# A graph-attention kernel: new warm-up matmuls, and a new order of the helper engines' work on the last tiles

**Profiler page.** The page is one execution under the profiler, slowest core; times in us unless marked ns, Lnnn a source line. Parts: engine busy times, 40 slices in busy tenths (PEclk is TensorE's granted clock), DMA queues, the critical chain, the costliest instruction groups (busy, mean ns, idle before and its releaser), DMA issues.

```text
span 108.6 us, 1452 instructions; the slowest of 8 cores (107.6 to 108.6 us)
## 1 busy us (share of the span) xinstructions
PE 100.5 (93%) x460; PEld 82.0 (76%) x460; DVE 85.9 (79%) x247; ACT 58.5 (54%) x116; POOL 29.7 (27%) x47
## 2 busy tenths in 40 slices
PE   5998999999999999999999999999999999999700
PEld 5956888886889888898888888888888888875200
DVE  0349981193697999999999999999999699988870
ACT  4223375699422024832824356862696683988770
POOL 3000038979993300000000400000210112550750
PEclk9999999999999999999999999999999999999997
DMA  2869999999960000000000000000000000207055
GB/s 69 208 232 332 290 326 305 335 300 318 248 244 11 3 0 0 6 0 0 0 3 0 0 0 0 0 0 0 3 6 0 0 0 0 97 0 290 0 188 199
DMA packets 6102, 10.89 MB, mean 100 GB/s; under 512 B 592, under 2 KB 976, under 8 KB 6096
## 3 DMA queue, kind: packets, MB, share of 16 engines
q1 hardware_dynamic: 5952, 10.55, 30.9%
q10 hardware_dynamic: 144, 0.26, 0.7%
HBM read 8.72 MB, written 2.10 MB: 100 GB/s over the span
## 4 chain that ended last, share of the span: by engine, by line
PE 67%; DMA 10%; SPq 8%; ACT 5%; DVE 4%; POOL 2%; issue 1%; POOLq 1%
DMA stage<-xT 10%; PE gram L305 7%; PE ring L288 7%; PE ring L289 7%; PE ring L328 7%; PE ring L327 7%; PE ring L290 7%; PE ring L329 7%; PE ring L270 3%; PE ring L271 3%; PE ring L272 3%; ACT zT L460 3%; SPq L227 2%; PE ring L340 2%; POOL rstd L1125 1%
## 5 line engine op out<-in xcount | busy, mean ns | idle before, releaser
L460 ACT ACTIVATE zT<-ring 128x512 fp32r<-128x512 f32 x18 | 10.4, 598 | 15.7 <-PE ring L290 13.6
L1125 POOL TENSOR_TENSOR rstd<-var_e,minus_half 128x1 f32<-128x1 f32 x16 | 8.6, 544 | 34.0 <-DVE var_e L884 33.8
L682 DVE TENSOR_TENSOR zT<-ring,zT 128x512 fp32r<-128x512 f32 x18 | 12.1, 688 | 5.3 <-ACT zT L460 5.1
L327 PE MATMUL ring<-lang_hi,hT_hi 128*128 128x512 f32 x32 | 12.4, 389 | 0.0
L328 PE MATMUL ring<-lang_lo,hT_hi 128*128 128x512 f32 x32 | 12.4, 389 | 0.0
L329 PE MATMUL ring<-lang_hi,hT_lo 128*128 128x512 f32 x32 | 12.4, 389 | 0.0
L728 DVE TENSOR_TENSOR S<-gram,turned 32x128 f32<-32x128 f32 x32 | 9.2, 287 | 1.0
L1119 POOL TENSOR_TENSOR scale<-sq_max,minus_half 128x4 f32<-128x4 f32 x2 | 2.1, 1072 | 25.2 <-DVE sq_max L768 25.2
L455 ACT ACTIVATE hT_hi<-stage 128x512 fp32r<-128x512 f32 x8 | 5.1, 634 | 7.3 <-DMA stage<-xT 7.3
L305 PEld LDWEIGHTS gram<-zT 128*128 128x128 f32 x64 | 8.1, 191 | 0.9 <-DVE zT L682 0.7
L305 PE MATMUL gram<-zT 128*128 128x256 f32 x64 | 8.4, 284 | 0.3 <-DVE zT L682 0.3
(11 more groups left out here) (139 smaller groups left out, 262.2 us busy)
## 6 DMA issues: line engine op xcount, KB each, us to landing
stage<-xT SPq DMA_DIRECT2D x8, 256.0 KB, 7.7
stage<-x SPq DMA_DIRECT2D x2, 1024.0 KB, 10.9
out<-stage SPq DMA_DIRECT2D x7, 256.0 KB, 2.2
stage<-w_gravT SPq DMA_DIRECT2D x4, 256.0 KB, 7.8
stage<-w_v SPq DMA_DIRECT2D x4, 256.0 KB, 7.6
stage<-w_oT SPq DMA_DIRECT2D x4, 256.0 KB, 7.6
stage<-w_langT SPq DMA_DIRECT2D x3, 256.0 KB, 6.1
stage<-w_langT SPq DMA_DIRECT2D x2, 128.0 KB, 3.3
```

What stands on the lines that cost most here:

```text
L327: pe.matmul(fill_bank(n), hT_hi[b][:, c, sl], M_hi[:, c, :], start=c == 0, stop=False)
L460: act.activation(dst, fill_bank(n), ACT.Copy).then_inc(taken_hi, 1)
L682: dve.tensor_tensor(lo, fill_bank(n), hi.bitcast(fp32), ALU.subtract).then_inc(taken_lo, 1)
L1125: pool.tensor_tensor(rstd[n][:, sl], var_e[n][:, sl], minus_half[:, 0:1], ALU.pow)\
```

**Timings so far.**

| | us |
|---|---|
| timed runs (2): lowest, median, highest | 111.51, 117.58, 123.66 |
| the profiled execution's own time | 110.69 |
| its span on the slowest core | 108.6 (all cores 107.6 to 108.6) |
| TensorE matmul busy | 100.5 (93%) |
| VectorE busy | 85.9 (79%) |
| ScalarE busy | 58.5 (54%) |
| GpSimd busy | 29.7 (27%) |

**Reference program.**

```python
z_l = einsum('bnd,ed->bne', h, W_lang);  z_g = einsum('bnd,ed->bne', h, W_grav)
v   = einsum('bnd,ed->bne', h, W_V)
zn  = z_l / max(norm(z_l), EPS)
A_l = max(einsum('bnd,bmd->bnm', zn, zn), 0) * not_eye
d2  = max(sq + swapaxes(sq) - 2 * einsum('bnd,bmd->bnm', z_g, z_g), 0)   # sq = sum(z_g * z_g)
A_g = exp(-d2 / (2 * sigma * sigma)) * not_eye
K   = w_l * row_stochastic(A_l * adj) + (1 - w_l) * row_stochastic(A_g * adj)
gnn = einsum('bne,de->bnd', einsum('bnm,bmd->bnd', K, v), W_O)
x   = layernorm(h + gnn)
out = layernorm(x + einsum('bnf,nm->bmf', x, adj * adj) + bias)
```

**Change tried.** The warm-up on zeros is now 5 plain fp32 matmuls of 128 columns, four that each fill one half of the output rows with 64 columns (two column groups, by turns), and six on rounded zeros (`zero_r`), three of 128 and three of 64 columns. The zeros of the warm-up are set by a memset a quarter as large, with the rest of KT set later, and GpSimd makes `zero_r`. On TensorE `attend(4)` and `mix(2)` change places, and `mix(3)` goes behind `y_fill(6)`. On ScalarE, VectorE and GpSimd the steps of the attention and of the two norms stand in another order. `STORED_BY_ACT` is written out; tile 6 is still stored by ScalarE's queue.

```diff
@@ -14,7 +14,7 @@
 DC = DIM // PART
 SQUARE = 32
 QUADRANTS = PART // SQUARE
-WARM_UP = 8
+WARM_UP = 5
 SMALL_COLS = 2 * NODES + 2
 EPS = 1e-8
 LN_EPS = 1e-5
@@ -26,7 +26,6 @@
 
 OUT_ON_DVE = (2, 3, 7)
 OUT_ON_ACT = tuple(t for t in range(TILES) if t not in OUT_ON_DVE)
-STORED_BY_ACT = (6,)
 WHOLE_TILES = (6, 7)
 
 LANG_STEPS = ("TURN_A TURN_B SUM_1 SUM_2 SUM_3 SUM_4 SUM_5 SUM_6 SUM_7 SUM WHOLE_A WHOLE DIAG SQ SQ_MAX POSITIVE TURNED "
@@ -87,6 +86,7 @@
         KT_hi = [sb(f"KT_hi{b}", [PART, TPB, PART], fp32r) for b in range(NB)]
         KT_lo = [sb(f"KT_lo{b}", [PART, TPB, PART], fp32r) for b in range(NB)]
         W1 = sb("W1", [PART, PART])
+        zero_r = sb("zero_r", [PART, PART], fp32r)
         W1_hi = sb("W1_hi", [PART, TILES, PART], fp32r)
         W1_lo = sb("W1_lo", [PART, TILES, PART], fp32r)
         W1_whole = sb("W1_whole", [PART, len(WHOLE_TILES), PART])
@@ -188,7 +188,7 @@
         HT0_LO = (2, 5, 7, 9)
         GRAV_LO = (3, 10, 11, 12)
         NEG_C_DONE, SCALARS_DONE = 2, 4
-        POOL_CONSTANTS, MASK_DONE, W1_DONE = 3, 6, 8
+        POOL_CONSTANTS, MASK_DONE, W1_DONE = 5, 8, 10
 
         def z_number(b, w, j):
             return b * Z_FILLS + w * DC + j
@@ -252,9 +252,7 @@
             sp.dma_start(bias_b[:, :], bias.to_broadcast([PART, DIM])).then_inc(bias_loaded, 16)
             sp.wait_ge(split_lo_pool, DC)
             sp.dma_start(x_in[1][:, :, :], x_blk[1]).then_inc(x_loaded[1], 16)
-            for t in range(TILES):
-                if t in STORED_BY_ACT:
-                    continue
+            for t in (0, 1, 2, 3, 4, 5, 7):
                 if t in OUT_ON_DVE:
                     sp.wait_ge(out_ready_dve, OUT_ON_DVE.index(t) + 1)
                 else:
@@ -401,6 +399,12 @@
             pe.wait_ge(pool_setup, 1)
             for n in range(WARM_UP):
                 pe.matmul(ring[0][:, 0:PART], KT[:, 0, :], KT[:, 0, :], start=True, stop=True)
+            for g in (0, 1, 0, 1):
+                rows = slice(g * NODES, (g + 1) * NODES)
+                pe.matmul(ring[0][rows, 0:NODES], KT[:, 0, rows], KT[:, 0, rows], start=True, stop=True)
+            pe.wait_ge(pool_setup, 2)
+            for cols in (PART, PART, PART, NODES, NODES, NODES):
+                pe.matmul(ring[0][:, 0:cols], zero_r[:, :], zero_r[:, 0:cols], start=True, stop=True)
 
             first_z()
             z_fill(0, GRAV, 0)
@@ -435,11 +439,11 @@
             mix(0)
             y_fill(5)
             mix(1)
+            attend(4)
             mix(2)
-            attend(4)
             attend(5)
+            y_fill(6)
             mix(3)
-            y_fill(6)
             y_fill(7)
             attend(6)
             attend(7)
@@ -613,37 +617,37 @@
             take_y(1)
             h1_high(0)
             take_y(2)
-            w1_high(0)
             kt_squares(1)
             seed_x(2)
+            h1_high(1)
             kt_high(1)
-            h1_high(1)
             take_y(3)
+            w1_high(0)
             w1_high(1)
             seed_x(3)
             h1_high(2)
+            take_y(4)
             w1_high(2)
-            take_y(4)
             seed_x(4)
             h1_high(3)
-            w1_high(3)
             take_y(5)
             seed_x(5)
             out_tile_norm(0)
+            w1_high(3)
             h1_high(4)
             h1_high(5)
+            out_tile_norm(1)
             w1_high(4)
-            seed_x(6)
             w1_high(5)
             take_y(6)
+            seed_x(6)
             seed_x(7)
             seed_bias(4)
-            out_tile_norm(1)
             take_y(7)
             seed_bias(5)
             seed_bias(6)
+            h1_high(6)
             seed_bias(7)
-            h1_high(6)
             w1_high(6)
             h1_high(7)
             w1_high(7)
@@ -1013,81 +1017,81 @@
             negate_mean(0, 0)
             guard_variance(0, 0)
             turn_weights(1)
-            kt_squares(1)
+            residual_sums(1)
             h1_low(0)
+            mean_variance(0, 1)
             take_y(2)
-            residual_sums(1)
-            w1_low(0)
-            mean_variance(0, 1)
             negate_mean(0, 1)
             guard_variance(0, 1)
-            kt_low(1)
+            kt_squares(1)
             h1_low(1)
+            residual_sums(2)
+            mean_variance(0, 2)
             take_y(3)
-            residual_sums(2)
-            w1_low(1)
-            mean_variance(0, 2)
             negate_mean(0, 2)
             guard_variance(0, 2)
+            w1_low(0)
+            kt_low(1)
+            h1_low(2)
             residual_sums(3)
-            h1_low(2)
+            take_y(4)
             mean_variance(0, 3)
+            w1_low(1)
+            negate_mean(0, 3)
+            mix_sums(0)
+            guard_variance(0, 3)
+            mean_variance(1, 0)
+            guard_variance(1, 0)
+            h1_low(3)
+            negate_mean(1, 0)
             w1_low(2)
-            negate_mean(0, 3)
-            take_y(4)
-            guard_variance(0, 3)
-            mix_sums(0)
-            h1_low(3)
-            w1_low(3)
-            mean_variance(1, 0)
             take_y(5)
             mix_sums(1)
-            guard_variance(1, 0)
-            negate_mean(1, 0)
             residual_sums(4)
+            mean_variance(1, 1)
+            mean_variance(0, 4)
             residual_sums(5)
-            mean_variance(0, 4)
+            guard_variance(1, 1)
+            negate_mean(0, 4)
             mean_variance(0, 5)
-            negate_mean(0, 4)
+            guard_variance(0, 4)
+            negate_mean(1, 1)
             negate_mean(0, 5)
-            guard_variance(0, 4)
             guard_variance(0, 5)
-            mean_variance(1, 1)
             mix_sums(2)
+            w1_low(3)
             h1_low(4)
             h1_low(5)
-            guard_variance(1, 1)
+            mean_variance(1, 2)
             w1_low(4)
-            negate_mean(1, 1)
-            mean_variance(1, 2)
+            guard_variance(1, 2)
             mix_sums(3)
-            w1_low(5)
-            guard_variance(1, 2)
             mean_variance(1, 3)
             guard_variance(1, 3)
             out_tile_norm(2)
+            w1_low(5)
             out_tile_norm(3)
             residual_sums(6)
             mean_variance(0, 6)
+            negate_mean(0, 6)
+            guard_variance(0, 6)
             residual_sums(7)
-            guard_variance(0, 6)
-            negate_mean(0, 6)
             mix_sums(4)
             mean_variance(0, 7)
             mean_variance(1, 4)
+            negate_mean(0, 7)
             guard_variance(0, 7)
-            negate_mean(0, 7)
+            guard_variance(1, 4)
             mix_sums(5)
-            guard_variance(1, 4)
             negate_mean(1, 4)
             mean_variance(1, 5)
             guard_variance(1, 5)
+            mix_sums(6)
             negate_mean(1, 5)
-            mix_sums(6)
             mean_variance(1, 6)
             guard_variance(1, 6)
+            negate_mean(1, 6)
             mix_sums(7)
-            negate_mean(1, 6)
             mean_variance(1, 7)
             guard_variance(1, 7)
             out_tile_norm(7)
@@ -1132,7 +1136,10 @@
                 pool.wait_ge(ln_step[1], t + 1)
                 pool.tensor_tensor(shift[:, sl], neg_m[1][:, sl], rstd[1][:, sl], ALU.mult).then_inc(shifted, 1)
 
-            pool.memset(KT[:, :, :], 0.0).then_inc(pool_setup, 1)
+            pool.memset(KT[:, 0, :], 0.0).then_inc(pool_setup, 1)
+            pool.wait_ge(pool_setup, 1)
+            pool.tensor_tensor(zero_r[:, :], KT[:, 0, :], KT[:, 0, :], ALU.add).then_inc(pool_setup, 1)
+            pool.memset(KT[:, 1:TPB, :], 0.0).then_inc(pool_setup, 1)
             pool.memset(W1[:, :], 0.0).then_inc(pool_setup, 1)
             pool.memset(minus_half[:, :], -0.5).then_inc(pool_setup, 1)
             masks_and_mix_weights()
@@ -1153,13 +1160,13 @@
             inverse_deviation(0, 0)
             inverse_deviation(0, 1)
             inverse_deviation(0, 2)
-            inverse_deviation(0, 3)
             inverse_deviation(1, 0)
             out_shift(0)
+            inverse_deviation(0, 3)
+            inverse_deviation(1, 1)
             inverse_deviation(0, 4)
+            out_shift(1)
             inverse_deviation(0, 5)
-            inverse_deviation(1, 1)
-            out_shift(1)
             inverse_deviation(1, 2)
             inverse_deviation(1, 3)
             inverse_deviation(0, 6)
```

**Predicted.** The prediction took TensorE to bound the kernel from about 8.6 to 97.4 us. Head 0, middle +0.1 and tail -0.1 us summed to 0 within half a microsecond: 111.0 us, range 109.9 to 112.4 us.

**Effect.** The kernel now needs 1.4% more time.

| | before | after |
|---|---|---|
| median of the timed runs | 111.23 us (10 runs) | 112.56 us (11 runs) |
| ratio to the kernel before, 95% interval | 1 | 1.0135 (1.0097 to 1.0174) |
| the profiled execution's own time | 110.69 us | 112.56 us |
| its spans on the eight cores | 107.6 to 108.6 us | 108.2 (core 5), the others 109.4 to 110.2 us |
| TensorE matmul busy (the page's core: 3 before, 2 after) | 100.5 us | 103.1 us |

The account below looks back on a forecast made before the run.

Parts of the forecast that it names:

- The tail: After about 97.4 us: the end hangs on tile 7, whose steps stay the same; mix_sums(6) leaves VectorE earlier; -0.1 us.
- The middle: About 8.6 to 97.4 us: same matmuls reordered, 0 to 0.5 us of new waiting at mix(2) and mix(3); +0.1 us.
- The head: Up to 8.58 us: warm-up starts and ends sooner, but the 0.69 us wait for grav_lo absorbs any shift; 0 us.
- The rival: Block 0's z matmuls at 1.2 GHz past 8.6 us, late W1_lo stalling mix(2), mix(3): about 113.5 us; over 2% slower: 0.08.

**Why the prediction was wrong.**

**The main cause.** The warm-up's six last matmuls, on rounded zeros and only 128 or 64 columns wide, left TensorE at 1.2 GHz on seven of eight cores until 9.1 to 10.6 us, where all eight had been at 2.4 GHz by 7.2 us at the latest. Put into the old kernel alone, the new warm-up gave a ratio of 1.0144 (1.0099 to 1.0189); the whole change had 1.0135, on another set of runs. With those six replaced by three plain matmuls of 128 columns, for the same time and with all else of the change kept, the ratio was 1.0030 (0.9995 to 1.0064).

**The tail was forecast right.** The prediction put it at -0.1 us: it held that the end hangs on tile 7, whose steps stay in place, and that tile 6's earlier variance is worth 0.1 us at most. Tile 6's variance did come 0.6 us sooner. The last output tile begins 7.85 us after attend(6) against 7.91 before: 0.06 us. One step between was not as forecast: mix(6) was to come 0.6 us sooner too, and came 0.2 us sooner.

**The middle was forecast nearly right.** The prediction allowed 0 to 0.5 us of new waiting for the late low parts of the scaled adjacency, and counted 0.1 us. TensorE is busy without a gap from 12 to 97 us, and from the first grav step to attend(6) the cores take 88.0 to 88.1 us, against 88.0 to 89.1 before. No new waiting came, and on the slowest core this stretch even became 0.56 us shorter, in part because a later TensorE no longer waits there for zT. The new order alone, with the old warm-up, left the typical core where it was (110.77 against 110.74 us) and had a ratio of 1.0047 (1.0011 to 1.0082), most of which comes from one core in each of three runs of ten; why those cores were late stays open.

**The head is the step that failed.** The prediction set it to 0: the z steps end in a wait of 0.69 us for the first grav weights, and "a clock that rises later has the same 0.69 us of slack". The slack is real, but was not compared with what a late clock costs. Twelve matmuls of 512 columns stand between the warm-up and that wait. At 0.43 instead of 0.23 us they take 12 x 0.20 = 2.4 us more, if the clock is low for all of them. On the slowest cores they took 5.26 us after and 3.14 us before, 2.12 us more. The prediction also had the warm-up end 0.2 to 0.5 us sooner. It began 0.32 us sooner, but its narrow matmuls are no shorter than wide ones (six in 1.31 us), and the first real matmul starts at 5.36 us instead of 4.75, 0.61 us later. So the first grav step moved by 0.61 + 2.12 - 0.69 = 2.04 us, from 8.58 us (slowest core before) to 10.62 us (slowest core after), and attend(6) from 96.8 us on the mean core to 98.4 us on the mean late one. Moreover that wait of 0.7 to 0.8 us stands in TensorE's waits on only two of the eight cores before. The rows for this were at hand: the first real matmuls before already ran partly at 0.43 us, and on core 5 until 7.2 us. That the clock would stay low under this warm-up could not be read from them; that it would cost more than the slack, if it did, could.

**The rival was named, with too small a chance.** The prediction's strongest way to the other side was this weaker warm-up, at 113.5 us; it gave slower by over 2% a chance of 0.08. The measured median, 112.56 us, lies between its point of 111.0 and that rival, just above the upper end of its range (112.4 us). Of the rival's two parts, a clock that stays low past 8.6 us and a wait of mix(2) and mix(3) for the late scaled adjacency, the first came and the second did not. The prediction blamed 64 columns and rounded operands alike. The runs say which: column groups of 64 did no harm when kept beside plain matmuls (ratio 1.0030); rounded operands did none when fed in 512 columns (none of 56 cores late, ratio 1.0037); plain operands in 32 columns did harm (20 of 32 cores late, ratio 1.0161). Here a core is called late when its span is 112.0 us or more, which none of the 232 spans of the kernel before is on those chips.

**What was measured of the cause, and what is argued.** Shown is that with narrow matmuls, each behind a weight load, in the last 1.2 to 1.7 us ahead of the real work the rise comes late on most cores, and that with three plain ones of 128 columns or three rounded ones of 512 in 1.3 to 1.45 us it does not. The reading that fits all six runs is that the harmful matmuls stream columns for only part of the 0.21 us between two of them, and the harmless ones for the whole; it is argued, and what the chip looks at was not measured. Which cores escape differs from run to run. The eight profiles show a pattern in it: of the 32 cores of the four kernels that end their warm-up narrow, nine had the clock up by 4.9 us, while the warm-up still ran, and 23 only from 8.8 to 10.7 us on; none rose in between. All 32 cores of the other four rose between 4.4 and 7.4 us. (These moments are estimates from the starts of single matmuls.) The Trainium skill, page "TensorE: Matmul & The Clock Gate", section "What's actually happening", says that the array's clock is low until activity releases it, and that the point of release depends on when the first matmul falls in a window that runs free. The trace agrees with both as far as it goes: within one execution one core was released by 4.3 us and seven between 9.1 and 10.6 us, under the same program. That the window's phase is what sets them apart, no run here shows. The same section says that after a first stretch of any matmuls everything runs at 2.4 GHz. Here the measurement decides otherwise: on the slowest core TensorE was busy from 0.99 us with one gap of 0.23 us, and was still at 1.2 GHz at 10 us.

**A second, smaller part.** In every kernel with the new warm-up the closing wait of the store queue for TensorE's sequencer is 0.5 us on all eight cores, with the old one 0.2 us. In the waits of the queue, before and then after (total, times and longest, in us):

```profile
SPq L46 <- PEq L46: 0.2, 1, 0.2
```

```profile
SPq L45 <- PEq L45: 0.5, 1, 0.5
```

From the end of the last output tile to the end of the span it is 2.8 to 2.9 us on all cores with the new warm-up made harmless by plain matmuls, and 2.5 us on all cores with the new order and the old warm-up. This fits what the two harmless warm-ups still cost on the median core: 111.14 us with the plain ones and 110.90 us with the wide ones, against 110.74 and 110.66 us of the kernel before. It was not forecast, and its cause stays open.

**What to carry to other kernels.**

A warm-up has to be judged by its last matmuls and not only by its length or by having no gap. Here plain fp32 ones of 128 columns and rounded ones of 512, right up to the first real matmul, were harmless; rounded ones of 128 and 64 columns and plain ones of 32 were not. Where between these the limit lies was not measured. Making them narrower saved no time either. Price a late clock before calling it hidden: count the matmuls ahead of the first wait that bounds the head, times the difference of their spacings (here 12 x 0.20 us), and set it against that wait (0.69 us). In a kernel on several cores the slowest counts, so a rise that comes late on some cores and not on others is paid in nearly every run: 65 of 88 cores of the changed kernel had spans over 109.0 us, and in each of the compared runs the slowest core was at 110.0 us or more.

**What the runs showed of the hardware.**

- The granted clock of a stretch stays 1.00 while matmuls run at half speed in the head (5.3 to 10.3 us, slowest core after); only their spacing (0.43 or 0.23 us for 512 columns) tells the two levels apart.
- A plain fp32 warm-up matmul of 32 columns, two passes, each with a weight load of 128 columns, took (5.78 - 4.05) / 4 = 0.43 us, as long as one of 128 columns takes in the same warm-up ((3.42 - 0.23 - 0.99) / 5 = 0.44 us, the gap of 0.23 us taken off). At 32 columns it saves no time over 128 at 1.2 GHz.
- Two column groups of 64 columns, by turns, made the passes short (eight in 0.62 us, 0.08 us each) and did not hinder the rise.
- With the new warm-up the kernel's closing wait for TensorE's sequencer is 0.3 us longer (0.5 instead of 0.2 us), 100 us after the warm-up.
